# A fused four-layer network on one core: in the last stage GpSimd takes the fourth key-value product from VectorE and two additions from TensorE

## What was changed

The product of key with the fourth value goes from VectorE's list to GpSimd's, between its two subtractions, with a semaphore of its own (`kv_last`). TensorE's output sum no longer contains the late input (an identity matmul) nor the output bias (four transposing matmuls). Instead GpSimd adds the bias to the late input (`bias_late`) ahead of its first subtraction, and, when ScalarE has copied the output sum out of PSUM (`o_taken`), adds that to it (`add_late`), which frees it for the store. The late input is loaded after this addition instead of after TensorE's sum. The bias is laid out by column instead of by token.

```diff
--- before.py
+++ after.py
@@ -952,7 +952,7 @@
         v_scaled = sem("v_scaled"); v_ready = sem("v_ready"); k_scaled = sem("k_scaled"); q_scaled = sem("q_scaled")
         bias_begun = sem("bias_begun"); biased = sem("biased"); absd = sem("absd"); expd = sem("expd"); lifted = sem("lifted"); lost_ready = sem("lost_ready")
         logd = sem("logd"); rectified = sem("rectified"); eased = sem("eased"); soft = sem("soft")
-        kv_ready = sem("kv_ready"); totalled = sem("totalled"); edge_zero = sem("edge_zero"); carry_ready = sem("carry_ready")
+        kv_ready = sem("kv_ready"); kv_last = sem("kv_last"); o_taken = sem("o_taken"); late_biased = sem("late_biased"); totalled = sem("totalled"); edge_zero = sem("edge_zero"); carry_ready = sem("carry_ready")
         state_ready = sem("state_ready"); queried = sem("queried"); summed = sem("summed")
         recip_ready = sem("recip_ready"); y_ready = sem("y_ready"); y_whole = sem("y_whole")
         hid_scaled = sem("hid_scaled"); hid_summed = sem("hid_summed"); tanh_ready = sem("tanh_ready"); gated_ready = sem("gated_ready")
@@ -993,11 +993,10 @@
                     sp.wait_ge(x_turned, b + 2)
                     load(b + 2)
                 if not (known(b) and b == 0):
-                    sp.wait_ge(out_summed, b)
+                    sp.wait_ge(o_ready, b)
                 sp.dma_start(xlate[:].rearrange("m (k p) -> m k p", k=4),
                              late[bass.ds(b, 1)].rearrange("o m k p -> (o m) k p")).then_inc(late_in, 16)
                 if not (known(b) and b == 0):
-                    sp.wait_ge(o_ready, b)
                     sp.dma_start(slots[bass.ds(b - 1, 1)].rearrange("o m k p -> (o m) k p"),
                                  o[:].rearrange("m (k p) -> m k p", k=4)).then_inc(out_done, 16)
                 for a in (1, 3) if left else (1,):
@@ -1025,18 +1024,37 @@
                 pool.wait_ge(lost_ready, b * 2 + (g + 1))
                 tt(part[:], part[:], lost[:], ALU.subtract).then_inc(eased, 1)
 
+            def bias_late(b):
+                pool.wait_ge(late_in, b * 16 + 16)
+                tt(xlate[:], xlate[:], outb[:], ALU.add).then_inc(late_biased, 1)
+
+            def add_late(b):
+                pool.wait_ge(late_biased, b + 1)
+                pool.wait_ge(o_taken, b + 1)
+                tt(o[:], o[:], xlate[:], ALU.add).then_inc(o_ready, 1)
+
             def inputs(b, u):
                 add_bias(key, 1, k_scaled, b, biased)
                 pool.wait_ge(v_scaled, b + 1)
                 pool.sem_inc(bias_begun, 1)
                 pool.dma_start(value[:], d["inb_value"][:], accum_op=ALU.add).then_inc(v_ready, 16)
                 add_bias(query[u], 0, q_scaled, b, biased)
+                if not (known(b) and b == 1):
+                    bias_late(b - 2)
                 take_lost(key, b, 0)
+                pool.wait_ge(soft, b * 2 + 1)
+                pool.wait_ge(v_ready, b * 16 + 16)
+                pool.wait_ge(state_ready, b * TERMS)
+                tt(kv[:, A - 1], key[:], value[:, A - 1:A].to_broadcast([P, A, HALF]), ALU.mult).then_inc(kv_last, 1)
                 take_lost(query[u], b, 1)
 
             def main(b, u, left):
                 if left:
                     inputs(b + 1, 1 - u)
+                else:
+                    bias_late(b - 1)
+                if not (known(b) and b == 0):
+                    add_late(b - 1)
                 for a in range(A):
                     pool.wait_ge(tanh_ready, b * A + (a + 1))
                     tt(gated[:, a], gated[:, a], outw[:, a], ALU.mult).then_inc(gated_ready, 1)
@@ -1046,6 +1064,8 @@
             pool.wait_ge(eased, 1)
             take_lost(query[0], 0, 1, prod[0])
             over_batches(pool, main)
+            bias_late(B - 1)
+            add_late(B - 1)
 
         @block.scalar
         def _(act):
@@ -1086,7 +1106,7 @@
             def take_out(b, divided):
                 act.wait_ge(out_summed, b + 1)
                 act.wait_ge(y_ready, divided * A)
-                nc.scalar.activation(o[:], p_out[:], ACT.Copy).then_inc(o_ready, 1)
+                nc.scalar.activation(o[:], p_out[:], ACT.Copy).then_inc(o_taken, 1)
 
             def main(b, u, left):
                 if left == 2:
@@ -1140,7 +1160,7 @@
                 if j == 0:
                     dve.wait_ge(soft, b * 2 + 1)
                     dve.wait_ge(v_ready, b * 16 + 16)
-                tt(kv[:, j], key[:], value[:, j:j + 1].to_broadcast([P, A, HALF]), ALU.mult).then_inc(kv_ready, 1)
+                tt(kv[:, j], key[:], value[:, j:j + 1].to_broadcast([P, A, HALF]), ALU.mult).then_inc(kv_ready if j < A - 1 else kv_last, 1)
 
             def column_carries(b):
                 dve.wait_ge(totalled, b + 1)
@@ -1208,8 +1228,6 @@
                 times_query(b, u, 4)
                 divide(b, u, 2)
                 divide(b, u, 3)
-                if left:
-                    keys_x_values(b + 1, 3)
                 hidden(b, u, 0)
                 hidden(b, u, 1)
                 if left:
@@ -1261,8 +1279,10 @@
                     pe.wait_ge(q_scaled, b + 1)
                     pe.wait_ge(soft, b * 2 + 1)
                 for j in js:
-                    if j < A:
-                        pe.wait_ge(kv_ready, b * A + (j + 1))
+                    if j < A - 1:
+                        pe.wait_ge(kv_ready, b * (A - 1) + (j + 1))
+                    elif j == A - 1:
+                        pe.wait_ge(kv_last, b + 1)
                     for i in range(A):
                         last = nc.tensor.matmul(p_turn[i * LANE:(i + 1) * LANE], pick[:, j], term(j, i),
                                                 start=(j == A), stop=(j == A - 1))
@@ -1323,16 +1343,12 @@
 
             def output(b):
                 if not (known(b) and b == 0):
-                    pe.wait_ge(o_ready, b)
-                pe.wait_ge(late_in, b * 16 + 16)
-                nc.tensor.matmul(p_out[:], ident[:], xlate[:], start=True, stop=False)
-                for a in range(A + 1):
-                    if a:
-                        pe.wait_ge(gated_ready, b * A + a)
-                    part = gated[:, a - 1] if a else outb[:]
+                    pe.wait_ge(o_taken, b)
+                for a in range(A):
+                    pe.wait_ge(gated_ready, b * A + (a + 1))
                     for k in range(4):
-                        last = nc.tensor.matmul(p_out[:, k * P:(k + 1) * P], part[:, k * P:(k + 1) * P], ident[:],
-                                                start=False, stop=(a == A and k == 3), is_transpose=True)
+                        last = nc.tensor.matmul(p_out[:, k * P:(k + 1) * P], gated[:, a, k * P:(k + 1) * P], ident[:],
+                                                start=(a == 0 and k == 0), stop=(a == A - 1 and k == 3), is_transpose=True)
                 last.then_inc(out_summed, 1)
 
             def main(b, u, left):
@@ -1468,7 +1484,7 @@
     a["hidw"] = by_column(f("L3_conv_hid_proj_weight"), (4,), 1).reshape(P, 4, 4, HALF)
     a["hidb"] = by_column(f("L3_conv_hid_proj_bias"), (4,), 1).reshape(P, 4, HALF)
     a["outw"] = by_token(f("L3_conv_out_proj_weight"), (4,), 1).reshape(P, 4, HALF)
-    a["outb"] = by_token(f("L3_conv_out_proj_bias"), (), 1).reshape(P, HALF)
+    a["outb"] = by_column(f("L3_conv_out_proj_bias"), (), 1).reshape(P, HALF)
     a["tri"] = (p[:, None] <= p[None, :]).astype(np.float32)
     a["pick"] = np.tile(np.eye(ATT + 1, 32, dtype=np.float32), (P, 1, 1))
     a["give"] = np.repeat((p[:, None] % 32 == np.arange(ATT + 1)).astype(np.float32)[:, :, None], P, axis=2)
```

## The computation

```python
qkv = in_proj_weight[None] * x[:, None, :, :, :, None] + in_proj_bias[None]
q, k, v = (qkv[:, i].reshape(n, -1, a) for i in range(3))
q = jax.nn.softplus(q)
k = jax.nn.softplus(k)
s = jnp.cumsum(k[:, :, :, None] * v[:, :, None, :], axis=1)
z = jnp.cumsum(k, axis=1)
numer = jnp.einsum('nsi,nsij->nsj', q, s)
denom = jnp.einsum('nsi,nsi->ns', q, z)[:, :, None]
y = numer / denom
y = jnp.concatenate([jnp.ones_like(y[:, :1]), y[:, :-1]], axis=1)
y = jnp.sum(hid_proj_weight[None] * y[:, None], axis=-1) + hid_proj_bias[None]
y = jnp.sum(out_proj_weight[None] * jnp.tanh(y), axis=1) + out_proj_bias[None]
return x + y.reshape(n, c, h, w)      # x here is the layer's input before the norm
```

## Baseline

| | |
|---|---|
| time, three executions | 3041.74, 3042.29, 3077.03 us (median 3042.29) |
| span of the profiled execution | 3151.1 us (its time without the profiler is not recorded apart) |
| busy, share of the span | VectorE 61%, GpSimd 54%, TensorE 49%, ScalarE 27% |
| one batch of the last stage (2498.69 to 2555.05 us) | 56.36 us |
| busy in that batch | VectorE 52.16, TensorE 50.70, ScalarE 28.31, GpSimd 27.55 us |
| granted TensorE clock in that batch | 1.00 |

### Its profile

One profiled execution on the slowest core, in us unless ns is written; L12 is line 12 of the kernel. 1 busy time (PEld: TensorE's weight loads), 2 busy tenths in 40 slices (PEclk: granted clock), 3 DMA queues, 4 the chain that ended last, 5 costly groups with the idle time before them and its releaser, 6 DMA issues. The chain is left out here.

```text
span 3151.1 us, 31529 instructions
## 1 busy us (share of the span) xinstructions
PE 1530.3 (49%) x11604; PEld 869.1 (28%) x11604; DVE 1932.1 (61%) x1751; ACT 863.4 (27%) x1126; POOL 1716.7 (54%) x1350
## 2 busy tenths in 40 slices
PE   3665641223222322223222220054689899898997
PEld 2544420101000100001000000044255555555555
DVE  4222145555555555555455545467899999999995
ACT  2111151111111111111111110053645545455451
POOL 2000017777777777777777777705345454454542
PEclk9788865555555555555555555568799999999999
DMA  9999854655455455554455445222222232222321
GB/s 365 406 429 429 369 168 138 161 145 141 132 149 148 131 137 138 154 139 136 135 143 150 135 131 140 92 114 70 61 80 65 58 90 55 77 69 57 89 55 54
DMA packets 335014, 467.54 MB, mean 148 GB/s; under 512 B 185697, under 2 KB 276853, under 8 KB 318961
## 3 DMA queue, kind: packets, MB, share of 16 engines
q1 hardware_dynamic: 273936, 297.33, 28.0%
q0 software_dynamic: 61024, 169.50, 20.0%
HBM read 381.16 MB, written 85.45 MB: 148 GB/s over the span
## 5 line engine op out<-in xcount | busy, mean ns | idle before, releaser
L435 POOL DMA_INDIRECT gath<-table,idx x1152 | 1215.1, 1055 | 433.2 <-issue 372.0
L610 DVE TENSOR_TENSOR gath<-gath,p_stat 128x2304 f32<-128x2304 f32 x128 | 327.0, 2554 | 748.1 <-DMA gath<-table,idx 684.8
L647 PE MATMUL p_z<-wz,pairs 128*128 128x384 f32 x384 | 261.4, 811 | 452.2 <-issue 448.1
L493 ACT ACTIVATE zt<-p_z 128x384 f32<-128x384 f32 x192 | 93.4, 492 | 980.8 <-remote 598.2
L647 PEld LDWEIGHTS p_z<-wz,pairs 128*128 128x128 f32 x384 | 98.7, 296 | 603.7 <-issue 591.6
L637 PE MATMUL p_conv<-sides,wconv 128*128 128x512 f32 x64 | 66.3, 1139 | 398.2 <-issue 253.2
L1042 POOL TENSOR_TENSOR gated<-gated,outw_early 128x512 f32<-128x512 f32 x64 | 134.9, 2109 | 211.8 <-ACT gated L1104 211.8
L1276 PE MATMUL p_state<-xt,tri_early 128*128 128x512 f32 x512 | 235.3, 602 | 28.7 <-DVE prod L1159 28.7
L1159 DVE TENSOR_TENSOR prod<-p_state,query 128x2048 f32<-128x2048 f32 x80 | 182.1, 2276 | 59.4 <-PE p_state L1286 59.4
L655 PE MATMUL p_y<-ident,yt 128*128 128x128 f32 x64 | 17.8, 434 | 388.5 <-DVE yt L618 388.5
L289 PE MATMUL acc<-ring,win_a 128*32 128x128 f32 x3072 | 134.2, 341 | 146.2 <-DMA ring<-in_w 129.6
(11 more groups left out here) (243 smaller groups left out, 3014.4 us busy)
## 6 DMA issues: line engine op xcount, KB each, us to landing
ring<-in_w SPq DMA_DIRECT2D x64, 2304.0 KB, 19.4
table<-zt SPq DMA_DIRECT2D x256, 144.0 KB
table<-zt SPq DMA_DIRECT2D x512, 72.0 KB
hidw<-in_hidw SPq DMA_DIRECT2D x34, 1024.0 KB, 5.0
gath<-table,idx POOLq DMA_INDIRECT x1152
value<-in_inb_value POOLq DMA_DIRECT2D x16, 1024.0 KB, 7.9
xt<-in_x SPq DMA_DIRECT2D x4, 1024.0 KB, 8.0
resid<-xt SPq DMA_DIRECT2D x32, 128.0 KB, 2.4
```

The costliest lines, as they stand in the source:

```text
L435: nc.gpsimd.indirect_dma_start(out=gath[:, t % SLOTS, k].rearrange("p n c -> p (n c)"), out_offset=None, in_=tables[u], in_offset=bass.Ind ...
L610: tt(g, g, w, ALU.mult).then_inc(weighted, 1)
L647: nc.tensor.matmul(p_z[i % ZS][:], pairs[u][:, 4 * J:4 * J + 4].rearrange("p j w -> p (j w)"), wz[:, m * WIDE:(m + 1) * WIDE], start=True, ...
```

## Forecast, written ahead of the run

The prediction took VectorE to bound the last stage (52.16 of 56.36 us a batch). It summed 4.35 - 1.6 + 1.05 + 0.5 = 4.3 us a batch, 64 us over 15 batches, plus 1.4 at the end: 3106 us, range 3075 to 3125.

## On the chip

The edit cost 2.3% of the run time.

| | before | after |
|---|---|---|
| time, median | 3042.01 us | 3114.48 us (3112.35 to 3119.83) |
| ratio, 95% interval | | 1.0231 (1.0174 to 1.0288) |
| first to last reciprocal of the last stage, 15 batches | 844.9 us, 56.33 each | 924.3 us, 61.62 each |
| granted TensorE clock over one of these batches | 1.00 | 0.94 |

The kernel became slower by 72.5 us. One of the four runs before took 3077.03 us and the other three 3040.30 to 3042.29, and the interval is wide: it holds 2%, so a loss of more than 2% is likely and not shown. In the two traces the 15 batches account for 79.4 us of difference and what follows the last reciprocal for -1.5; the span of the trace before is 3151.1 us, above its timed runs, as its earlier layers took longer, so the earlier layers are not compared.

What follows compares the result with a forecast made beforehand.

Steps and rivals of the forecast that it cites:

- The main cause: Last stage, key-value products: GpSimd's product gets in between two VectorE instructions and VectorE waits, losing about 4.35 us a batch.
- What VectorE gained: After the last division: without the fourth product the next multiply starts earlier, limited by ScalarE's edge; 1.6 us gained a batch.
- The two additions: GpSimd's late sum, ready during the first hidden multiply, costs about 1.05 us a batch; its bias sum, beside PSUM work, nothing.
- A further collision: GpSimd's first gated product may now meet another SBUF addition of VectorE: 0 to 1.05 us, entered as 0.5 a batch.
- The step that was missing: TensorE in the last stage: said not to end the batch, its removed output-sum work off the path; no clock cost priced.
- The end: After the last batch: 1.4 us more for the last sum, once.
- The other side: Last stage: GpSimd's product, held back until VectorE works from PSUM, costs nothing; only the 1.6 us gain counts, about 3020 us.

## Review

### Why the prediction was right

The prediction was 3106 us, range 3075 to 3125; measured 3114.48. Its direction and its main mechanism held; one term was missing and two were too large. Part of the nearness of the number is luck, as is said below.

**The main cause.** GpSimd's product of key and the fourth value reads SBUF while VectorE multiplies key by the other values, with both of its inputs in SBUF. It gets in between two VectorE instructions, and the next takes 6631 ns instead of 2283: 4.35 us a batch, as forecast from the 4.56 us of GpSimd's equally wide subtraction. With only the product moved the kernel took 3113.1 us against 3040.2, a loss as large as that of the whole change. With GpSimd writing a constant into the same tile for as long, reading nothing, it took 3039.0 against 3040.2, and no VectorE product was stretched. So it is the reading of SBUF and not GpSimd's time or the later signal. The Trainium skill says the same in "SBUF — State Buffer", section "Who interferes with whom": a VectorE instruction with two SBUF inputs contends with a GpSimd instruction that reads SBUF, not with one that only writes it. The traces here agree, with 4.35 us lost against a reading product and nothing against the writing of a constant.

**What VectorE gained.** With one product less on its list VectorE was forecast to gain 1.6 us a batch, limited by the edge that ScalarE sets rather than by the 2.2 us of the product. Measured: from the start of the last division to the first hidden multiply 2.81 us before and 1.14 after, 1.67 gained.

**The two additions.** GpSimd's addition of the late input to the output sum was forecast to cost 1.05 us beside VectorE's first two hidden multiplies. Measured: the pair takes 5.57 us instead of 4.49, 1.08 lost. Its addition of the bias was forecast to cost nothing. Measured: it runs from 2516.22 us for 1.27 us, and none of VectorE's instructions beside it is longer than before.

**A further collision.** GpSimd's first multiply by the output weights, the gated product, was forecast to meet another addition of VectorE's for 0 to 1.05 us, taken as 0.5. The addition of the query's logarithm did take 3.36 us instead of 2.28, but the hidden pair after it fell from 5.54 to 4.46, since the gated product that used to run into it had moved: the net is 0.

**The step that was missing: TensorE's clock.** The prediction held that TensorE is not what ends the batch, and priced no clock. The stretched product leaves TensorE idle for 3.59 us and, after 1.07 us of work, for 3.41 more. The granted clock over a batch is 0.94 instead of 1.00, and the last query sum (TensorE's adding up of the query's products, which VectorE's last division needs) takes 3.67 us instead of 1.96, with VectorE waiting 3.24 us for it instead of about 1.5. That is 1.7 us a batch, some 25 us in all. The stretch is enough for such a fall, as it came in every batch of the kernel with the product alone too, but it is not the only thing that brings one. With only the additions moved the clock fell in all 15 batches, and with GpSimd filling instead of multiplying in 12 of 15, each time at less cost, as TensorE has less output work and stands idle for 2.72 us before that sum instead of 1.46. The prediction had put the TensorE work that was taken out of the output sum off the path and at no cost; it seems that it had kept the clock up, but no run takes it away alone. A variant with short all-zero matmuls in these gaps bears the size out in its batches at full clock, 60.22 us against 61.90; it took 3105.6 against 3035.9 in all, as the clock then mostly fell at a later place. The Trainium skill's "TensorE: Matmul & The Clock Gate", section "What's actually happening", names two levels of this clock, 1.2 and 2.4 GHz, set by how busy the engine has lately been. The trace agrees: the granted clock is 0.50 from 2540 to 2546 us, the lower of the two, and the sum takes nearly twice its time.

**The end.** Forecast 1.4 us more for the last addition. That addition took 1.26 us, but what follows the last reciprocal took 48.7 us in the trace after against 50.2 before, where VectorE waited longer for a load of weights (4.04 us against 2.30). So the term did not show.

**The sum with measured terms.** Stretched product, VectorE's gain, late addition, further collision and clock give 4.35 - 1.67 + 1.08 + 0 + 1.71 = 5.47 us, against 61.90 - 56.4 = 5.5 in the batches of the middle of the stage. The average over all 15 is 5.29 us or 79 us; timed, the loss is 72.5 us with an interval of 53 to 88. The forecast had 4.3 us a batch, and its own terms, 64 and 1.4 us over 3042.3, add up to 3108 rather than 3106. A missing term of some 25 us left it only 8 us short, because 0.5 us a batch and 1.4 at the end were too much and the timed loss came out below that of the traces: that much is luck.

**The other side.** The prediction named as the strongest way to a gain that GpSimd's product would be held back until VectorE works from PSUM and would then cost nothing, with 3020 us. With a wait added that holds it back so, the product indeed costs nothing, but the kernel takes 3089.7 against 3035.9: GpSimd's next operation, the query's subtraction, loses its harmless place and stretches the first hidden multiply from 2.3 us to 5.8, or to between 4.1 and 5.3 in the batches in which VectorE had first waited for a query sum partly at half clock.

**Not in proportion.** With only the additions moved the kernel took 3066.0 against 3040.2, though beside the product they add about 0.5 us a batch. Part of their price alone is a fall of the clock (in most batches at the last query sum, in others at a hidden sum, 3.01 us instead of 1.97), and the batch with the product has such a fall anyhow.

### What to carry to other kernels

In these kernels GpSimd work that reads SBUF was free for VectorE only where VectorE read at most one input from SBUF at that moment, and GpSimd work that only writes was free beside the rest too. Count GpSimd's whole list, since an operation that is put into the one harmless place pushes out the one that stood there. An operation twice as slow on GpSimd, set beside VectorE's SBUF work, costs VectorE nearly its GpSimd duration (4.35 of 4.54 us here) and saves at most its VectorE one (1.67 of 2.28). Any new wait on the path should then be followed to TensorE: the idle time that it makes there can be paid a second time as half clock. Work taken off TensorE, even off the path, also lengthens its idle time (from 1.46 us to 2.72 here).

### What was not expected of the hardware

- GpSimd does not wait for the end of a run of back-to-back VectorE instructions that read twice from SBUF. It was let in after the one that was running: recorded from 2530.11 us, 5.92 us long, with the third of three VectorE products taking 6.63 us, in three kernels (6631, 6666, 6656 ns: the changed one, the one with the product alone and the one with 12 all-zero matmuls a gap).
- The clock also fell in kernels where TensorE stood idle for less than in the changed one. With only the additions moved it fell in every batch, with idle times of 2.7 and 2.4 us and a little less output work. The kernel before kept 1.00 in 14 of the 15 batches, with idle times of at most 1.6 us, and fell to 0.97 over the first, with one of 2.65. And with the constant fill, batches of one and the same work came out at full clock (55.85 us) or with a fall (57.25 us); what decides between them these runs don't show.
- Matmuls put into gaps to hold the clock up can move its fall instead: with 12 in each of the two gaps around the stretched product it fell in 12 of the 15 batches some 15 us later.
